# A weighted sum issued in two parts on TensorE, and a written-out order for the drain of the first stage

## What was changed

- `mix` is split. `mix_direct` waits for `weigh_direct` alone (its own semaphore `direct_weighed`) and does the two identity products, own rows and direct neighbours. `mix_edges` waits for `weigh_extra` and does the four matmuls through the maps, then says `mixed`. PE's order of a step is `scatter`, `spread`, `mix_direct`, `mix_edges`. The matmuls are the same in number and shape; their order of summation differs.
- `run` takes a list `last`. The first 64 steps are as before; what is left of the lags is issued in the order of that list, on DVE, ACT and PE.
- `first_product` of the last tile writes to `p_pack` in place of `p_first`, so it waits for the last `search` and not for the update of tile 62.
- POOL's `gather` becomes `ask_direct` (lag 0) and `ask_extra` (lag 1). In all steps POOL now asks for the direct neighbour of tile t before the extras of tile t-1.

```diff
-            run(pool, (gather, 0))
+            run(pool, (ask_direct, 0), (ask_extra, 1))
...
-            run(dve, (name_extras, 2), (update, 4), (map_extras, 1), (norm, 4), (search, 0), (sort, 0), (mark, 0))
+            z = TILES - 1
+            run(dve, (name_extras, 2), (update, 4), (map_extras, 1), (norm, 4), (search, 0), (sort, 0), (mark, 0),
+                last=((name_extras, z - 1), (map_extras, z), (update, z - 3), (norm, z - 3), (name_extras, z),
+                      (update, z - 2), (norm, z - 2), (update, z - 1), (norm, z - 1), (update, z), (norm, z)))
...
+                last=((copy_hT, z - 2), (copy_gT, z - 4), (first_norm, z - 1), (write_rows, z - 5), (list_neighbours, z), (count_extras, z),
+                      (keep_maps, z - 1), (pick_extras, z - 1), (write_rows, z - 4), (deviation, z - 3), (copy_hT, z - 1),
+                      (second_norm, z - 3), (first_norm, z), (keep_maps, z), (pick_extras, z),
+                      (deviation, z - 2), (second_norm, z - 2), (copy_gT, z - 3), (copy_hT, z), (write_rows, z - 3),
+                      (deviation, z - 1), (second_norm, z - 1), (copy_gT, z - 2), (write_rows, z - 2),
+                      (deviation, z), (second_norm, z), (copy_gT, z - 1), (write_rows, z - 1), (copy_gT, z), (write_rows, z)))
...
-                if not (isinstance(t, int) and t == 0):
+                if t == TILES - 1:
+                    pe.wait_ge(searched, TILES)
+                elif t > 0:
 
                     pe.wait_ge(upd_step, (t - 1) * UPD + 2)
...
+                last=((spread_extras, z - 1), (turn_first, z - 2), (first_product, z - 3), (turn_second, z - 4),
+                      (table_product, z - 5), (first_places, z), (table_product, z - 4), (turn_first, z - 1), (spread_extras, z),
+                      (first_product, z - 2), (turn_second, z - 3), (table_product, z - 3), (turn_first, z),
+                      (first_product, z - 1), (turn_second, z - 2), (sum_flags, z), (first_product, z), (table_product, z - 2),
+                      (turn_second, z - 1), (table_product, z - 1), (turn_second, z), (table_product, z)))
...
-            def mix(k, r):
+            def mix_direct(k, r):
 
                 t = pair_no(k, r)
-                pe.wait_ge(weighed, (t + 1) * 2)
+                pe.wait_ge(direct_weighed, t + 1)
                 if later_pair(k):
                     pe.wait_ge(added, t - RING2 + 1)
                 both = p_mix[r][:].rearrange("p (a d) -> p a d", a=2)
-                nc.tensor.matmul(both, ident[:], G[r][:, :, 0, 0:D], start=True, stop=False)
+                for j in range(ROWS):
+                    nc.tensor.matmul(both, ident[:], G[r][:, :, j, 0:D], start=(j == 0), stop=False)
+
+            def mix_edges(k, r):
+                pe.wait_ge(weighed, pair_no(k, r) + 1)
+                both = p_mix[r][:].rearrange("p (a d) -> p a d", a=2)
                 for a in range(2):
                     for c in range(CHUNKS):
-                        nc.tensor.matmul(both[:, a], edges_to_rows(r, a, c), E[r][:, a + c, 0:D], start=False, stop=False)
-                last = nc.tensor.matmul(both, ident[:], G[r][:, :, 1, 0:D], start=False, stop=True)
+                        last = nc.tensor.matmul(both[:, a], edges_to_rows(r, a, c), E[r][:, a + c, 0:D], start=False,
+                                                stop=(a == 1 and c == CHUNKS - 1))
                 last.then_inc(mixed, 1)
-            run_pairs(pe, (scatter, 0), (spread, 1), (mix, 1))
+            run_pairs(pe, (scatter, 0), (spread, 1), (mix_direct, 1), (mix_edges, 1))
```

More of the change, by code:

```diff
@@ L230, in later_round, with run @@
                 return not isinstance(k, int) or k > 0
-            def run(eng, *stages):
+            def run(eng, *stages, last=()):
                 def step(k, r):
@@ L238, in step, with first_bank @@
                             stage(k + (r - lag) // depth, (r - lag) % depth)
-                for t in range(total + max(lag for _, lag in stages)):
+                for t in range(total + (0 if last else max(lag for _, lag in stages))):
                     step(t // depth, t % depth)
+                for stage, t in last:
+                    stage(t // depth, t % depth)
             return num, later_round, run
         num, later_round, run = steps(RING, TILES)
+        def first_bank(k, r):
+            return p_pack if num(k, r) == TILES - 1 else p_first
         def x_tile(k, r):
@@ L295, in gpsimd_fill_lists, with ask, ask_direct @@
             pool.wait_ge(h0_out, 16)
-            def gather(k, r):
+            def ask(r, j):
+                nc.gpsimd.indirect_dma_start(
+                    out=h0g[r][:, j:j + 1], out_offset=None, in_=h0_dram[:, :],
+                    in_offset=bass.IndirectOffsetOnAxis(ap=nbr[r][:, j:j + 1], axis=0),
+                    bounds_check=N - 1, oob_is_err=False).then_inc(h0_in[r], 16)
+            def ask_direct(k, r):
                 t = num(k, r)
@@ L588, in write_rows @@
                 act.dma_start(row_tiles[:, t, :], rows[t % 2][:]).then_inc(row_out[r], 16)
+            z = TILES - 1
             run(act, (list_neighbours, 1), (count_extras, 1), (keep_maps, 2), (pick_extras, 2),
[L590 removed]
+                (first_norm, 2), (copy_hT, 3), (copy_gT, 5), (deviation, 4), (write_rows, 6), (second_norm, 4),
+                last=((copy_hT, z - 2), (copy_gT, z - 4), (first_norm, z - 1), (write_rows, z - 5), (list_neighbours, z), (count_extras, z),
[4 more added lines that the diff above has]
+                      (deviation, z), (second_norm, z), (copy_gT, z - 1), (write_rows, z - 1), (copy_gT, z), (write_rows, z)))
         def tensor_fill_lists(pe):
@@ L661, in first_product @@
                 for c in range(CHUNKS):
-                    last = nc.tensor.matmul(p_first[:, D:D + 1], map_[r][:, c * P:(c + 1) * P],
+                    last = nc.tensor.matmul(first_bank(k, r)[:, D:D + 1], map_[r][:, c * P:(c + 1) * P],
                                             h0g[r][:, DIRECT + c:DIRECT + c + 1], start=(c == 0), stop=(c == CHUNKS - 1))
@@ L710, in pack_second @@
                 pack(k, r, 1)
-            run(pe, (spread_extras, 2), (turn_first, 3), (sum_flags, 3), (first_product, 4), (turn_second, 5), (table_product, 6),
-                (pack_first, 0), (first_places, 1), (pack_second, 0))
+            z = TILES - 1
+            run(pe, (spread_extras, 2), (turn_first, 3), (first_product, 4), (turn_second, 5), (table_product, 6),
+                (pack_first, 0), (first_places, 1), (pack_second, 0),
+                last=((spread_extras, z - 1), (turn_first, z - 2), (first_product, z - 3), (turn_second, z - 4),
[3 more added lines that the diff above has]
+                      (turn_second, z - 1), (table_product, z - 1), (turn_second, z), (table_product, z)))
         tiles_listed, list_step, d_done = sem("tiles_listed"), sem("list_step"), sem("d_done")
```

26 lines of the change are left out of this document (10 added, 16 removed).

## The program it belongs to

```
h = relu(layernorm(x))
s = adj @ h[:, 0]
x = x + relu(h @ w_self.T + s[:, None] * sum(w_neigh, axis=1)[None, :])
h = relu(layernorm(x))
Wh = (h @ W) in 4 heads of 64;  sl = <Wh, a_l>;  sr = <Wh, a_r>        (per head)
e[n, m] = leaky_relu(sl[n] + sr[m]) where adj[n, m] or n == m, else -inf
x = x + elu(softmax(e, over m) @ Wh)
```

## Baseline

| | |
|---|---|
| median of 3 runs | 1027.8 us (1026.97 to 1028.31) |
| the profiled execution | 1028.79 us, its span 1027.0 us |
| busy share of the span | PE 72%, PEld 47%, DVE 71%, ACT 34%, POOL 35% |
| mean granted TensorE clock | 0.899 of full |
| `adj` loads | 128 DMAs of 2 MB, 70.9% of 16 engines' span |
| chain that ended last | DMA 57%, PE 29%, DVE 8% |

### Profiler output for the unedited kernel

The page is one execution under the profiler, slowest core; times in us unless marked ns, Lnnn a source line. Parts: engine busy times, 40 slices in busy tenths (PEclk is TensorE's granted clock), DMA queues, the critical chain, the costliest instruction groups (busy, mean ns, idle before and its releaser), DMA issues.

```text
span 1027.0 us, 14091 instructions
## 1 busy us (share of the span) xinstructions
PE 734.3 (72%) x3473; PEld 485.7 (47%) x3474; DVE 733.8 (71%) x2968; ACT 344.9 (34%) x1225; POOL 362.2 (35%) x430
## 2 busy tenths in 40 slices
PE   1267867878677887767777777876557777777775
PEld 1034544545444455444444454544445555555554
DVE  6667776767767677776867777677358878777785
ACT  1024343333434334343433434333413333232332
POOL 0022323232322323232322323223276655555650
PEclk9988999989999889988989899888669899888998
DMA  9999999999999999999999999991234445444541
GB/s 301 416 421 418 422 422 421 422 422 422 424 420 423 418 422 410 414 417 411 405 398 419 404 422 406 409 415 39 86 89 132 126 126 134 125 126 129 133 127 42
DMA packets 68467, 321.98 MB, mean 314 GB/s; under 512 B 13743, under 2 KB 47628, under 8 KB 52000
## 3 DMA queue, kind: packets, MB, share of 16 engines
q1 hardware_dynamic: 44160, 293.88, 70.9%
q0 software_dynamic: 13824, 17.44, 7.0%
q10 hardware_dynamic: 10400, 9.74, 2.8%
HBM read 308.25 MB, written 17.07 MB: 317 GB/s over the span
## 4 chain that ended last, share of the span: by engine, by line
DMA 57%; PE 29%; DVE 8%; SPq 2%; issue 2%; POOL 0%; ACT 0%; ACTq 0%; POOLq 0%; DVEq 0%
DMA big<-in_adj_dram 56%; PE p_pack L694 8%; PE p_u L984 6%; PE p_gT L970 3%; PE p_u L981 3%; DVE big L1107 3%; PE p_hT L957 3%; PE p_u L985 2%; SPq L252 2%; PE p_row L984 2%; DVE p_cnt L1101 1%; DMA x_rows<-in_x_dram 1%; DVE big L1097 1%; PE p_row L981 1%; PE p_row L985 1%
## 5 line engine op out<-in xcount | busy, mean ns | idle before, releaser
L694 PE MATMUL p_pack<-big,pack_w 128*128 128x512 fp8e5 x1024 | 290.2, 432 | 153.7 <-DMA big<-in_adj_dram 140.4
L305 POOL DMA_INDIRECT h0g<-h_table,nbr x192 | 192.2, 1001 | 475.8 <-ACT nbr L542 369.1
L694 PEld LDWEIGHTS p_pack<-big,pack_w 128*128 128x128 fp8e5 x1024 | 100.0, 103 | 293.7 <-issue 208.2
L939 POOL DMA_INDIRECT big<-row_table,lists x160 | 160.6, 1003 | 114.4 <-PE p_u L985 44.2
L376 DVE MAX8 tops<-p_pack 128x8 f32<-128x256 f32 x128 | 48.9, 424 | 130.8 <-PE p_pack L694 130.8
L510 ACT ACTIVATE nbr<-keys 128x1 uint32<-128x1 f32 x64 | 13.0, 203 | 352.5 <-DVE keys L411 352.5
L681 PE MATMUL p_row<-w_gat_and_heads,big 128*128 128x264 f32 x256 | 69.6, 396 | 0.6 <-ACT rows L586 0.6
L657 PE MATMUL p_u<-wselfT,big 128*128 128x256 f32 x256 | 69.4, 396 | 0.0
L981 PE MATMUL p_u<-big,ident 128*128 128x512 f32 x48 | 29.5, 699 | 50.3 <-DVE big L1107 50.3
L984 PE MATMUL p_u<-big 128*128 128x256 f32 x192 | 63.4, 491 | 0.0
L570 ACT ACTIVATE big<-x_rows,nm,rs 128x256 f32<-128x256 f32 x64 | 38.4, 600 | 62.3 <-DVE nm L482 61.3
(11 more groups left out here) (156 smaller groups left out, 1434.3 us busy)
## 6 DMA issues: line engine op xcount, KB each, us to landing
big<-in_adj_dram SPq DMA_DIRECT2D x128, 2048.0 KB, 18.3
row_table<-rows ACTq DMA_DIRECT2D x64, 132.0 KB, 9.5
big<-row_table SPq DMA_DIRECT2D x32, 264.0 KB, 3.2
x_rows<-in_x_dram SPq DMA_DIRECT2D x8, 1024.0 KB, 12.8
out_dram<-big SPq DMA_DIRECT2D x32, 256.0 KB, 3.3
h0g<-h_table,nbr POOLq DMA_INDIRECT x192, 6.2
big<-row_table,lists POOLq DMA_INDIRECT x160
big<-in_L_gnn_w_self_dram ACTq DMA_DIRECT2D x1, 256.0 KB, 5.0
```

Of the source, the lines that this page charges most:

```text
L305: nc.gpsimd.indirect_dma_start(out=h0g[r][:, j:j + 1], out_offset=None, in_=h0_dram[:, :], in_offset=bass.IndirectOffsetOnAxis(ap=nbr[r][: ...
L694: last = nc.tensor.matmul(p_pack[:], pack_w[:, block_no, :], low_bytes(n % HALVES)[:, i, :], start=(block_no == 0), stop=(block_no == BLOC ...
L939: nc.gpsimd.indirect_dma_start(out=dst, out_offset=None, in_=row_dram[:, :], in_offset=bass.IndirectOffsetOnAxis(ap=lists[r][:, n:n + 1], ...
```

## Measured

New time over old: 0.9515, so faster.

The changed kernel takes 978.1 us (median of 3 runs, 973.68 to 981.74) against 1027.8. The ratio is 0.9515, with a 95% interval of 0.9451 to 0.9579. The profiled execution took 973.68 us, of which 971.8 are its span.

The account below looks back on a forecast made before the run. It took no engine as full and a circle of waits through PE and DVE as the bound. Steps -50.5, kernel end -2.0 and drain +1.0 made -51.5: 977.3 us profiled, 976.5 median, range 969 to 989.

Parts of the forecast that it names:

- The circle: Second stage: `mix`, `scatter`, `spread`, DVE to L1107, `mix` again; the split takes PE off it and both DVE waits go.
- S: Second stage: the start of `place`(t) on DVE, from which the forecast counts the times within a new step.
- The covers: Second stage: margins by which PE's results precede DVE's need, 1.2 us or more at L1052 and 0.6 at L1097.
- The step: Second stage: DVE is late next, 6.65 us a step, bounds 6.5 and 6.8; 31 steps 207.5 for 258.0, -50.5.
- the first step: Second stage: 8 us estimated for the first of 31 steps, in which PE still runs at the low clock.
- The clock: Second stage: PE keeps no hole as long as today's 2.1 us, so a full granted clock is expected.
- Rival 2: Second stage: only the clock is won, `scatter` stays late for DVE; steps of 7.53, total 1002; chance 0.07.
- The end of the kernel: From the last L1107 to the last result: `mix` is 1.99 us shorter, so -2.0.
- The drain: Between the load and the second stage: same work in new order, +1.0 us taken, bounds -2 and +2.7.
- one of two or three products may be slow: Drain: after PE's hole of some 3 us the low clock may double a table product, up to +2.2 us.
- chain of 11.1 us: Drain: from 725.4 to the last row's write at 736.5, against 10.8 us and 736.1 before.
- Rival 1: Second stage: POOL becomes the bound and its gathers slow, 7.2 us a pair, total 992; chance 0.13.

Follow-up runs that it names:

- e5_hole_filled: Kernel before, with the two identity products done once more for nothing in PE's hole and `mix` still whole behind `weigh_extra`: 1003.39 us, ratio 0.9775.
- e2_drain_only: Changed kernel with `mix` in one part as before, so only the drain's order, POOL's order and the bank are new: 1033.27 us, ratio 1.0058.
- e0_after_again: The changed kernel measured again with nothing altered: 978.12 us, ratio 0.950 to the kernel before.
- e4_other_order: Changed kernel with POOL's order undone, ACT's `copy_gT` ahead of the next tile's normalisation and two PE steps for tile 63 earlier: 972.54 us, ratio 0.9446.
- e1_split_only: Kernel before with the split of `mix` and nothing else: 971.35 us, ratio 0.9426.
- e4_again: The same kernel as `e4_other_order`, run in a later group: 969.45 us, ratio 0.9451.
- e10_later_take_low: `e4_other_order` with `take_low` moved behind `mask` in DVE's order: 976.1 us, ratio 0.9491.
- e9_one_sbuf_input: `e4_other_order` with `take_low` reading one input from SBUF and one from PSUM, exponential part left out: 969.48 us, ratio 0.9431.

## Afterwards

### Why the prediction was right, and where it was off

It was right in direction, size and mechanism of the second stage: 976.5 forecast, 978.1 measured, and 977.3 for the profiled execution, which took 973.68. The drain was not right. Point by point:

- **The circle.** `mix_edges` was put at S-0.5, `scatter` at S+1.6, L1052 at S+3.8, L1097 at S+4.1, the end of `mix_direct` at S+5.4. With S at 860.66 the trace has -0.50, +1.66, +3.76, +3.95 and +5.40. `scatter` and `spread` ended a little late, at S+2.7 and S+3.6 for S+2.4 and S+3.4: the text took their lengths from the chain of the earlier trace rows, whose pieces (0.83 and 0.91) end where the next begins, while in the timeline they run 1.07 and 1.06. The covers were 1.0 and 0.3 us, in place of 1.2 and 0.6, and that was enough. Both DVE waits are gone.
- **The step.** 6.65 was taken, 6.51 measured, at the low end of 6.5 to 6.8. The sum of DVE's work with its small overlaps (6.57 in the text) would have been the better base. Over 31 steps the gain is 55.8 and not 50.5; the forecast's 8 us for the first step, which took 6.45, is in that difference too.
- **The clock.** Full, as forecast; PE has holes of 0.62 and 0.16 us a step in place of 2.1. `e5_hole_filled` shows that this alone is worth 24.1 us. Rival 2 (steps of 7.53) is just what that kernel does: 7.54. The 8.32 us of the mean step were called the mean of 7.53 and 9.22, which would be 8.38: the two kinds did not alternate strictly, and the first and last steps (9.85 and 6.48) are of neither kind.
- **The end of the kernel.** -2.0 forecast, -1.7 measured.
- **The drain is the term that was mis-sized.** +1.0 taken, bounds -2 to +2.7; +3.7 in the trace, and +6 us in the time of `e2_drain_only`, outside the bounds. The order of waits in the chain was right. Counted from the end of the last packing matmul, which is 1.7 us earlier in the after trace than in the earlier trace rows's (1.5 by its start), `mapT` comes when the text says (713.67 + 1.7 = 715.4) and so does `copy_gT`(60) (720.77 + 1.7 = 722.5). What failed is the step "one of two or three products may be slow". Three were slow, 3 x 1.0 us, and the transposes and the first product beside the first of them cost another 0.4. The text had seen that `copy_gT` stands behind the next tile's normalisation, and had allowed for the clock behind the first hole of 3 us, but not for the holes that the same order makes further on: PE idles 3.04, 1.58 and 2.24 us ahead of its products, and the clock is at 0.50 for 17.3 us of the drain. Its chain of 11.1 us also has every product at full speed, while the 10.8 of before, to which it is held, contain a slow one (2.10). The last row's DMA at 738.28 lies in the forecast 734 to 739 only because this trace's last load was early; in `e0_after_again` it is issued at 741.98.
- **Rival 1**, POOL slowed by DVE, was given 0.13 and a case of 1.137 for all gathers, with the narrow spread of L1107 against it. That argument failed: L1107 reads one operand from PSUM, and what is held is mostly the gather and not DVE. The hold is real, but it is large only when a gather begins inside `take_low`. In the changed kernel's trace none does (its gathers are 1000 ns on average, 160 of them, and the longest 1142), so the rival did not decide the time. Where it happens (17 waits, 7.1 us in `e4_other_order`; 9 waits, 4.5 us in `e1_split_only`) the 31 steps take 207.5 and 205.4 us for 202 to 203.
- **The two errors cancel**: steps 5.3 us better than forecast, drain 3 to 5 us worse. The near hit of the total is partly luck.

What stays open is what sets the phase between the gathers and `take_low`. The same kernel ran once in each way (`e4_other_order` 207.5, `e4_again` 203.0), and its single runs fall at 968.6 to 969.9 with one at 979.1. That the phase makes this difference in the unprofiled runs is argued, not shown. Nor is it shown why the changed kernel's own runs spread over 973.7 to 981.7.

### What to carry to other kernels

When no engine is full, look for the circle and ask which work in it waits for less than its place in the queue says: here two of three parts of a sum needed only an earlier result, and moved into an idle stretch they shortened the chain and kept the clock up, two gains of about the same size. Price each new wait on PE twice, once for the wait and once for what runs at half the clock behind it. Measure the parts of a change alone: here one part gave all of the gain and the other took 6 us of it back. And read a short stretch such as a drain from more than one trace: with one and the same order it came out up to 2.6 us longer or shorter.

### What the runs showed of the hardware that was not expected

- An indirect gather of POOL that begins while DVE does a 128x512 operation on two SBUF operands is held until about 0.55 us into those 0.68 us. Measured: 0.10 in 1.46 us, 0.23 in 1.32, 0.31 in 1.24, 0.37 in 1.18, 0.46 in 1.09, 0.53 in 1.02. One that begins 0.08 before it takes 1.00, and where the two begin within 0.03 us of each other the gather takes 1.00 and the DVE instruction 0.72 to 0.75. The Trainium skill, page SBUF — State Buffer, section Who interferes with whom, says that a Vector instruction with two SBUF inputs contends with a GpSimd instruction that reads SBUF. The traces agree (the gather reads its row numbers from `lists` in SBUF), and the price is up to 0.5 us a hit for `take_low`.
- The same relation fits a shorter and a longer one with two SBUF operands, each until 0.12 to 0.14 us before its own end: `place` (0.34 us) holds a gather that begins 0.08 into it until 0.20 (1.12 us, `e10_later_take_low`), and L1059 (1.22 us) holds one that begins 0.20 into it until 1.10 (1.90 us, `e9_one_sbuf_input`).
- A DVE instruction with one SBUF operand and one in PSUM does not hold it: 1.00 us for a gather that begins 0.86 into 1.22, and none over 1.01 us among 536 that begin anywhere in `weigh_direct` (1.22 us) or `weigh_extra` (0.95 us).
- Neighbours on DVE started 0.19 us apart where the second did not wait for what the first wrote, and 0.31 where it did (through a semaphore), behind the same first instruction of 0.27 to 0.28 us.
